# Two layers of a graph network on one core: two of GpSimd's three tiny operations in each edge row are left out

## The diff under test

`go(n, c, ...)` issued a tiny addition on GpSimd (128 x 1) in three places of a row: ahead of the eight gathers, where it carried the wait for `e_mixed`, between the fourth and the fifth gather, and ahead of the four scatters, where it carried the wait for `e_out`. Each also waited for the one of the row before. Now the wait for `e_mixed` stands directly ahead of the first gather, the eight gathers follow each other, and only the addition ahead of the scatters is left.

```diff
-    pause_go = sb("pause_go", [P, 3])
+    pause_go = sb("pause_go", [P, 1])
...
-            def go(n, c, name, count):
-                if name:
-                    pool.wait_ge(sem(name), count)
-                if c >= 1:
-                    pool.wait_ge(sem(f"e_paused{n}"), c)
-                pool.tensor_tensor(pause_go[:, n:n + 1], eps_col[:], eps_col[:], ALU.add).then_inc(sem(f"e_paused{n}"), 1)
-
...
                     pool.wait_ge(sem("e_turned_s"), c - 3)
                     pool.wait_ge(sem("e_turned_d"), c - 3)
-                go(0, c, "e_mixed" if c >= 4 else None, TILES * (c - 3))
+                    pool.wait_ge(sem("e_mixed"), TILES * (c - 3))
                 gather_tile(c, 0)
                 gather_tile(c, 1)
-                go(1, c, None, 0)
                 gather_tile(c, 2)
                 gather_tile(c, 3)
...
-                go(2, c, "e_out", c + 1)
+                pool.wait_ge(sem("e_out"), c + 1)
+                if c >= 1:
+                    pool.wait_ge(sem("e_paused"), c)
+                pool.tensor_tensor(pause_go[:], eps_col[:], eps_col[:], ALU.add).then_inc(sem("e_paused"), 1)
```

## What the kernel has to compute

```python
h = maximum(layernorm(x), 0)
m = concat([h[dst], h[src]]) @ W_pre.T + b_pre          # one message for each edge
agg = concat([segment_max(m), segment_min(m), mean, std])   # by dst
scaled = concat([agg, agg * log(deg + 1), agg / log(deg + 1)])
x = x + (concat([h, scaled]) @ W_post.T + b_post) @ W_lin.T + b_lin
h = maximum(layernorm(x), 0)
a = segment_sum(edge_attr, dst) / maximum(count, 1)
x = x + relu(concat([h, a]) @ W1 + b1) @ W2 + b2
```

## Where the time went without the edit

| | |
|---|---|
| median of 3 runs | 1677.88 us (1662.1 to 1688.7) |
| profiled execution, its own time | 1669.63 us |
| its span | 1667.8 us |
| TensorE matmul busy | 1430.0 us (86%) |
| VectorE busy | 1288.9 us (77%) |
| ScalarE busy | 1159.4 us (70%) |
| GpSimd busy | 1087.6 us (65%) |
| mean granted TensorE clock | 0.928 of full speed |

### Its profile

How to read it: one execution, slowest core, us unless ns; L and a number is a source line. 1 busy time by engine, 2 the same in 40 slices (tenths; PEclk the granted TensorE clock), 3 DMA queues, 4 the chain that set the end, 5 groups by cost and what they waited for, 6 DMA issues and landing times.

```text
span 1667.8 us, 34363 instructions
## 1 busy us (share of the span) xinstructions
PE 1430.0 (86%) x8403; PEld 1209.7 (73%) x8403; DVE 1288.9 (77%) x4180; ACT 1159.4 (70%) x2812; POOL 1087.6 (65%) x1134
## 2 busy tenths in 40 slices
PE   2899999999999559797977988889897989797795
PEld 2789999999998448575856767767676767586684
DVE  5899999999999169575865777768686868686692
ACT  1799999999998358565754766666666757575572
POOL 1777777777777627574757566667575757576722
PEclk9799999999999879798988999999898979799997
DMA  3455555555557323332323232333332424243300
GB/s 87 159 203 203 205 207 206 203 201 201 201 203 271 113 73 111 84 103 82 108 73 108 92 101 91 105 100 113 96 111 79 126 79 129 75 118 97 111 17 16
DMA packets 128441, 210.95 MB, mean 126 GB/s; under 512 B 19710, under 2 KB 66041, under 8 KB 128394
## 3 DMA queue, kind: packets, MB, share of 16 engines
q1 hardware_dynamic: 106442, 162.88, 29.9%
q0 software_dynamic: 21952, 47.55, 9.6%
HBM read 123.96 MB, written 90.27 MB: 128 GB/s over the span
## 4 chain that ended last, share of the span: by engine, by line
PE 55%; issue 15%; another core or an unknown queue 9%; DVE 7%; ACT 7%; POOL 4%; DMA 1%; SPq 0%; DVEq 0%; ACTq 0%; POOLq 0%
PE bank L548 11%; PE bank L557 5%; PE bank L582 4%; PE bank L586 4%; PE bank L583 4%; PE bank L669 3%; PE bank L567 3%; PE bank L568 3%; PE bank L569 3%; PE bank L531 3%; PE bank L539 3%; PE bank L642 2%; PE bank L644 2%; ACT nx L791 2%
## 5 line engine op out<-in xcount | busy, mean ns | idle before, releaser
L582 PE MATMUL bank<-comb_lo,agg_hi 128*128 128x384 f32 x784 | 283.5, 362 | 33.7 <-issue 16.8
L586 PE MATMUL bank<-comb_hi,agg_lo 128*128 128x384 f32 x784 | 272.4, 347 | 12.0 <-issue 11.3
L583 PE MATMUL bank<-comb_hi,agg_hi 128*128 128x384 f32 x784 | 272.0, 347 | 10.5 <-issue 10.3
L423 POOL DMA_INDIRECT rows<-table,index x196 | 235.6, 1202 | 60.8 <-issue 60.8
L457 POOL DMA_INDIRECT y<-nout,index x196 | 207.8, 1060 | 54.5 <-issue 54.5
L423 POOL DMA_INDIRECT hs<-table,index x196 | 200.2, 1021 | 45.4 <-issue 40.4
L415 POOL TENSOR_TENSOR pause_go<-eps_col 128x1 f32<-128x1 f32 x147 | 44.3, 301 | 262.8 <-DVE nx L1156 200.0
L1136 DVE SCALAR_TENSOR_TENSOR part<-bank,factor,rows 128x128 f32<-128x128 f32 x196 | 66.8, 341 | 191.6 <-remote 151.1
L548 PE MATMUL bank<-w_sb,nut 128*128 128x128 f32 x1568 | 201.0, 281 | 0.9 <-ACT nut L779 0.7
L390 POOL TENSOR_TENSOR runs<-rows,b_all 128x512 f32<-128x512 f32 x98 | 125.8, 1284 | 112.9 <-DVE rows L1063 112.9
L548 PEld LDWEIGHTS bank<-w_sb,nut 128*128 128x128 f32 x1568 | 183.2, 192 | 20.1 <-issue 11.1
(11 more groups left out here) (174 smaller groups left out, 3885.9 us busy)
## 6 DMA issues: line engine op xcount, KB each, us to landing
table<-rows SPq DMA_DIRECT2D x98, 512.0 KB, 3.4
nx<-in_x SPq DMA_DIRECT2D x98, 256.0 KB, 2.8
y<-nout SPq DMA_DIRECT2D x98, 256.0 KB
inv<-inv_row SPq DMA_DIRECT2D x49, 256.0 KB
keepm<-keepm_row SPq DMA_DIRECT2D x49, 256.0 KB
attr<-in_edge_attr SPq DMA_DIRECT2D x48, 256.0 KB
keep<-keep_row SPq DMA_DIRECT2D x49, 128.0 KB
reset<-reset_row SPq DMA_DIRECT2D x49, 128.0 KB
```

The source lines that it names most:

```text
L423: pool.indirect_dma_start(out=to[:, s, j, :], out_offset=None, in_=of, in_offset=bass.IndirectOffsetOnAxis(ap=column(which, c, j), axis=0) ...
L582: pe.matmul(acc[:, 0:SCALERS * P], hi, w_lo, start=False, stop=False, skip_group_check=True)
L583: pe.matmul(acc[:, 0:SCALERS * P], hi, w_hi, start=False, stop=False, skip_group_check=True)
L586: mm = pe.matmul(acc[:, 0:SCALERS * P], lo, w_hi, start=False, stop=(a == SD), skip_group_check=True)
```

## Forecast, written ahead of the run

The prediction took the edge stage's end to depend on stalls lasting until GpSimd's unbroken row is over. Shorter stalls (-8 us) and broken ones running on (+7 us) nearly cancel, so it forecast no change, 1676 us, range 1630 to 1715.

## Measured

Change in run time: +2.3%.

The changed kernel takes 1720.99 us, the median of 10 runs (1696.7 to 1732.1), against 1680.2 us (1662.1 to 1688.7): a ratio of 1.0227, 95% interval 1.017 to 1.0284. It is slower; whether by more than 2% the interval leaves open. Beside other kernels, later, the same changed kernel was measured again at 1.0154 (1.0067 to 1.0242) of the kernel before. Ratios here are of the fast runs alone, so they are not always the quotient of the medians beside them.

What follows compares the result with a forecast made beforehand.

Steps and rivals of the forecast that it cites:

- GpSimd's tiny operations are mostly off the path: GpSimd in the edge stage: removing 98 of 147 tiny operations saves 29.5 us there, mostly off the path.
- stalls in which the other engines stand until GpSimd's unbroken row is over: Edge stage: ScalarE's copy of the turned rows waits 130.6 us in 13 places, seemingly until GpSimd's row ends.
- the 15 us stall that it was read from: ScalarE's longest wait, 15.13 us until 1261.69, ending 0.8 us after the last scatter of a GpSimd row.
- They come once in an iteration of the loop over four chunks, some eleven times: Edge loop: the stalls come about once in each iteration over four chunks, some eleven in all.
- a term of -8 us for shorter stalls: GpSimd's row gets some 0.7 us shorter, so about eleven stalls end that much sooner: -8 us.
- +7 us for broken ones that run on: About three stalls the middle operation broke may run to the row's end: +18 us, counted under half, +7.
- The middle operation, between the fourth and the fifth gather, is an opening that breaks a stall: Amid GpSimd's gathers: one wait ended at 1168.30, 0.85 us after this operation; about three stalls counted as broken so.
- The strongest way to the other side: Without gaps at GpSimd's tiny operations, all eleven stalls last 15 us, more appear: +50 us, 1725; slower by over 2%: 0.23.

## Review

### Why the prediction missed

What was foreseen: no change, 1676 us (1677.88 - 8 + 7 makes 1677), range 1630 to 1715, with half a chance of a time within 2% of before. What came: 1721 us, 2.3% slower, 6 us above the range.

- "GpSimd's tiny operations are mostly off the path; taking away 98 of them frees some 30 us of it for nothing": right. It has 33.0 us less work, and its wait for the mix grew from 166.8 to 243.7 us.
- "What the end depends on are stalls in which the other engines stand until GpSimd's unbroken row is over": right that stalls set the time, and the runs speak for GpSimd's row as their place. When GpSimd of the changed kernel had to wait ahead of its gathers until TensorE had turned the chunk before, ScalarE's wait for the turned rows fell from 123.4 us in total to 1.1 us and the kernel took 1639.6 us (four runs, 1587.8 to 1662.8), less than with all three operations (1687.5 us beside it). "Until the row is over" is too strict: in the 15 us stall that it was read from, two of the late updates came in the middle of the row (1251.69 and 1253.84 us; it ended at 1260.90), and only the last one behind it.
- "They come once in an iteration of the loop over four chunks, some eleven times, so their number stays": this is the step that failed. Once in four steps is what most of the pass of before shows, but it is not fixed: the changed kernel stalls at every second step, two for each iteration, and the count of steps over 22 us rose from 12 to 20 in 40. The sum had a term of -8 us for shorter stalls and +7 us for broken ones that run on, and none for new stalls in steps that had none. The long stalls (steps over 29 us) did not get shorter, 31.5 us in the mean of 5 against 31.1 us of 7. The stalled steps of 22 to 29 us take 25.8 us in the mean where an ordinary one takes 18.2 us. Ten more of them, less two of the long ones, make the 50 us by which those 40 steps grew; the other eight steps gave 11 us back, which leaves the measured 38 us.
- "The middle operation, between the fourth and the fifth gather, is an opening that breaks a stall": wrong. It rested on one coincidence, a wait that ended 0.85 us behind the start of one of 49 middle operations. With the middle operation alone put back the kernel stayed 2.4% slower than before (1.0238, interval 1.0153 to 1.0322). In the trace of before no update of TensorE arrived while a middle one ran.
- The strongest way to the other side, 1725 us, "the gaps at the tiny operations are what lets the others through", had the time and the direction, and its "some more appear" is what came. Its other half is not: it would have every stall last 15 us, and the new ones are short.

The main cause: the first tiny operation, behind the wait for the mix and ahead of the eight gathers, was not idle work. With it alone put back the kernel took 1684.2 us against 1687.5 us for the kernel before, ratio 1.0 (0.9953 to 1.0047), and again 0.9956 (0.9911 to 1.0) in a later set of runs, where the changed kernel was at 1.0154.

How it acts is seen only in part. Before, in 13 rows, TensorE's updates of semaphores for the end of a chunk arrived 0.7 to 2.4 us behind its records, in bunches of two to four, while the first operation ran. Without it the first gather starts 0.8 us behind the mix instead of 1.0. The bunch can still come ahead of it, but the update that ScalarE's copy of the normed rows waits for then comes late more often: 3 to 11 us behind its record in 7 of 39 cases of before, in 14 of 30 of the changed kernel, in 8 of 35 with the first operation alone put back, in 15 of 28 with the middle one alone, and in none of 38 with the wait for TensorE's turning. In one step looked at closely it came 6.1 us late, where its like before came at once. ScalarE waits for it, VectorE and TensorE wait for ScalarE, and the step takes 23.0 us instead of 18.8. TensorE's granted clock, in the mean over the kernel, fell from 0.928 to 0.914, and the same 8403 matmuls were busy for 1454.0 us instead of 1430.0; whether that is a consequence of its standing more or adds to the loss was not separated. That GpSimd's row is what holds the updates is argued from these counts, not shown.

What the gathers' records show is GpSimd's own part of a DMA. The Trainium skill, "Perfetto Trace Analysis", section "DMA Instruction — SWDGE (GPSIMD)", says that such a record ends when the last descriptor is written, not when the data have moved. The trace agrees: in most chunks the last updates of the gathers came 1.5 us behind the end of the last gather's record of 0.95 us. What stands beside the late updates, then, is GpSimd's part of twelve DMAs of about 1 us each with gaps of 0.3 us, while the DMA engines' mean busy share between 600 and 1600 us is 0.33 before and 0.32 after. That this part and not the transfer holds the updates is argued, not shown.

The Trainium skill, "SBUF — State Buffer", section "SBUF: two separate sides", says that on the engines' side only the port pair that VectorE and GpSimd share causes waiting, and that TensorE never waits for anyone there. The trace fits that as to the pair: a gather's record is 0.94 to 1.01 us with VectorE idle and 1.82 us beside two of its scans in a row. No run here shows by which way TensorE's updates are held, nor whether TensorE itself stands or only its updates do.

Left open, then: the path of the collision, and whether the first operation acts more by its 0.2 us or by standing there. On one chip a wait of 0.2 us without operation came to 1.0061 (1.0021 to 1.0101) of before and an operation without the 0.2 us to 1.0005 (0.9959 to 1.0052); on another, where the kernel before takes 1605 us instead of 1684 us, they came to 1.0509 (1.0417 to 1.0601) and 1.0225 (1.0095 to 1.0355). In one profiled execution of each on the first chip, the wait alone had 15 stalled steps, 8 of them over 29 us, and the operation alone 20, none of them over 29 us, where the changed kernel had 20 and 5: the time seems to act on the short stalls and the operation on the long ones.

### What to carry to other kernels

An instruction that only costs time on an engine that waits anyway can still hold a long run of DMA issues back, and others' signals may be out by then; before it is taken out, look at what arrives while it runs, not at what it costs. Count the stalled steps and look at where each one starts; a single stall that ends beside an instruction names nothing. Where an engine with slack issues indirect DMAs in long rows, try letting it wait for the signal that the others need next: here that one wait, in the changed kernel, brought the median from 1687.5 us (the kernel before) to 1639.6 us, 2.8%, in four runs that spread from 1588 to 1663 us, and its profiled execution has no step over 25 us between chunks 5 and 44.

### What the runs showed of the hardware that was not expected

- TensorE's semaphore updates can arrive 15 us and more behind the records of the matmuls that post them, while GpSimd issues a row of twelve indirect DMAs with gaps of 0.3 us. In a stall of 15.13 us in the profile of the kernel before, the update for the turned senders came 15.0 us late and that for the turned receivers 16.7 us, the latter at 1261.66 us, as the row's last record had ended at 1260.90. Two more updates of the same chunk's end came earlier, in the middle of the row: that for the second layer's output 8.0 us late at 1251.69 us, that for the turned attributes 9.7 us late at 1253.84 us. TensorE's records are modelled, so part of such a distance, some 2 us in ordinary steps, may be theirs.
- A wait that the profile puts down to "remote" on a kernel of one core was in these places a late update of an engine of the same core.
- The kernel before took 1680 to 1688 us in three sets of runs and 1605 us in a fourth, on another chip, with its granted clock at 0.953 to 0.958 in the three quickest runs there instead of 0.922 to 0.939 in two of the other sets. What makes the difference is not shown.
